# Layer 0 of a bidirectional GRU: transposed x kept on chip, h stored by ScalarE in one piece per step

## The chip, the cores and the metric

The kernel runs on one core of a Trainium2 chip. The metric is the device time of one execution in microseconds (us). Engines are TensorE (PE), VectorE (DVE), ScalarE (ACT), GpSimd (POOL) and SyncE (SP), which here only issues DMAs; DMAs issued by any of them run on the core's 16 DMA engines.

## The reference

A recommender model for a batch of 1024. The session part is a two-layer bidirectional GRU over 30 steps with 64 hidden units per direction:

```
sess = concat([emb_item[past_interactions_sess], emb_act[past_actions_sess]], axis=2)   # 1024 x 30 x 256
sess = bigru_layer(sess, wih0, whh0, bih0, bhh0)                                        # 1024 x 30 x 128
sess = bigru_layer(sess, wih1, whh1, bih1, bhh1)
pooled_sess = max(sess, axis=1)

def step(h, p):                       # p = x @ wih.T + bih, per direction
    r = sigmoid(p[:, :H] + h @ whh[:H].T + bhh[:H])
    z = sigmoid(p[:, H:2*H] + h @ whh[H:2*H].T + bhh[H:2*H])
    n = tanh(p[:, 2*H:] + r * (h @ whh[2*H:].T + bhh[2*H:]))
    h = (1 - z) * n + z * h
```

Beside it stand embeddings of single ids, the maximum over the embeddings of 10 past interactions (`pooled`), and products of these. All go through a batch norm, a dense layer of 1920 x 1852, a second batch norm with further features (the continuous ones and their squares among them), a dense layer of 256 and a sigmoid.

## The kernel before

The program is written by hand for each engine: every engine runs its own list in order and waits on semaphores. Data is kept transposed, features on partitions and the batch of 1024 in two chunks (c = 0, 1) of 512 columns. Both directions are computed together: step S takes x of time S for the forward and of time 29 - S for the backward direction, so the times (j, 29 - j) form pair j, and pair j serves steps j and 29 - j. A half-step N = 2S + c is one chunk of one step.

Layer 0 has two parts. In steps 0 to 13 x is still being fetched: GpSimd gathers rows of the item table, 128 rows per indirect DMA, 16 of them per pair in four quarters, into a ring of two pairs (`work`); TensorE transposes each quarter (L477) and ScalarE evacuates it (L707) into the tiles of that pair. From step 14 on, which uses the last pair, steps 15 to 29 use x in the reverse order of pairs.

Of the 15 transposed pairs (two tiles of 512 KB each) 9 stay on chip. Pairs 0 to 5 (`KEPT` = 6) are stored to DRAM by ScalarE (`store_pair`, L711, L712, tensor session_x_T) in steps 0 to 5, and SyncE loads them back (`load_x`, L294, L295) in steps 15 to 20 for steps 24 to 29.

For a half-step TensorE computes the x product (L492, L496), the product with a one-hot of the action (L501, L506) and the products with h (L518, L527); ScalarE computes the r gate (L716), the z gates (L719, L720) and the tanh (L729); VectorE does the rest (L949, L955, L957, L962) and writes the new h (L967). h has two buffers, so the h of step S overwrites that of step S - 2, and L967 waits until the store of the old one has landed.

SyncE's list per step of layer 0 is: two loads of action rows for step S + 4 (`load_actions`, L300, L301), then for each chunk a wait for the new h and two stores (`store_h`, L312 forward half, L314 backward half, 64 partitions of 2 KB), and in steps 15 to 20 two loads of x.

When the session's gathers are issued, GpSimd gathers the 10 columns of past interactions (`past_column`, into E slot 5 and then into the ring) and five features (into `E`, slots 0 to 4), 8 gathers each. VectorE takes the maximum of a past column at certain places of layer 0 (`past_max`, L975). After the last h TensorE transposes the features (L584), two engines evacuate them (L786, L1005), and layer 1 begins, for which SyncE loads h back from DRAM.

Of the kernel before, what the change touches and what calls it, by code (L numbers as in the profile page):

```python
# [13 lines left out]
P = 128  # L14
H = 64
T = 30
# [6 lines left out]
KEPT = 6  # L23
FROM_DRAM = T - KEPT
LOOP = 4
NPAST = 10
STATS_END = T // 2 + 7
# [6 lines left out]
SMALL = T + 4  # L34
# [19 lines left out]
def rec_kernel(nc, d, out):  # L54

    xT_dram = nc.dram_tensor("session_x_T", (T, P, B), F32, kind="Internal").ap()
# [4 lines left out]
    with ctx:  # L61
# [54 lines left out]
        with ExitStack() as gru:  # L116
            def gb(name, shape, dt=F32):
                return gru.enter_context(nc.sbuf_tensor(name, shape, dt))


            h = gb("h", [P, 2, C, CW])
            gb("unused", [P, 12 * P])
# [3 lines left out]
            work = gb("work", [P, 14 * B])  # L126

# [22 lines left out]
        kept = {8: (0, 1), 9: (2, 3), 10: (4, 5), 11: (7, 8), 12: (12, 13)}  # L150
        kept = {j: [XH[:, k, :] for k in tiles] for j, tiles in kept.items()}
        kept[6], kept[7] = [[xs[:, par, f, :] for f in range(2)] for par in range(2)]
        kept[13], kept[14] = xe_of[1], xe_of[0]

        def pair_x(j):

            return kept[j] if j >= KEPT else xe_of[j % 2]

        def step_x(S):

            j = T - 1 - S
            return pair_x(S if S < PAIRS else (j if j >= KEPT else PAIRS - 1 - (S - FROM_DRAM)))
# [17 lines left out]
        feat_rows = XH[:, 6, 0:B // 2].bitcast(BF16)  # L180
# [26 lines left out]
        s_xd = [sem(f"pair_x_stored{i}") for i in range(2)]  # L207
        s_xs = [sem(f"step_x_loaded{i}") for i in range(2)]
        s_xback = [sem(f"stored_x_back{i}") for i in range(KEPT)]
        s_ar = [sem(f"step_actions_loaded{i}") for i in range(4)]  # L210
# [6 lines left out]
        s_hs = [[sem(f"h{i}_stored{c}") for c in range(C)] for i in range(2)]  # L217
# [51 lines left out]
        def _(sp):  # L269
# [21 lines left out]
            def load_x(S):  # L291

                x = step_x(S)
                sp.dma_start(x[0], xT_dram[S]).then_inc(s_xback[S - FROM_DRAM], 16)  # L294
                sp.dma_start(x[1], xT_dram[T - 1 - S]).then_inc(s_xback[S - FROM_DRAM], 16)  # L295
# [12 lines left out]
            def store_h(S, to):  # L308
                for c in range(C):

                    sp.wait_ge(s_h, 2 * S + c + 3)
                    sp.dma_start(h0_dram[S, 0:H, c * CW:(c + 1) * CW], h[0:H, to, c, :])\  # L312
                        .then_inc(s_hs[1 - to][c], 16)
                    sp.dma_start(h0_dram[T - 1 - S, H:P, c * CW:(c + 1) * CW], h[H:P, to, c, :])\  # L314
                        .then_inc(s_hs[1 - to][c], 16)

            sp.wait_ge(s_small, 16)
            for S in range(2):
                load_actions(S)
# [8 lines left out]
            for S in range(2, 4):  # L328
                load_actions(S)
# [5 lines left out]
            for k in range(NS):  # L335
                sp.dma_start(feat_rows[32 * k:32 * k + 32, :], small_dram[T + k].partition_broadcast(32))\
                    .then_inc(s_frow, 16)

            sp.wait_ge(s_c2, 1)
# [5 lines left out]
            sp.dma_start(w2r[:, 2], d["w2"][:, MT]).then_inc(s_w2[2], 16)  # L345
            for S in range(T):
# [9 lines left out]
            for c in range(C):  # L356
                for i in range(2):
                    sp.wait_ge(s_hs[i][c], 16 * T + 1)
            load1(0, 0)
# [27 lines left out]
        def _(pool):  # L387
# [22 lines left out]


            at = T + NPAST
            for k, (slot, table) in enumerate(((G_ITEM, "emb_item"), (G_LAST, "emb_item"), (G_LCI, "emb_item"),
                                               (G_CITY, "emb_city"), (G_CP, "emb_cp"))):
                past_column(k + 1)
                for b in range(BT):
                    gather(E[:, slot, b, :], col(at + slot)[:, b:b + 1], d[table], s_fgath)
            for k in range(6, NPAST):
# [45 lines left out]
        def _(pe):  # L464
# [97 lines left out]
            for S in range(PAIRS, T):  # L562
                if S >= FROM_DRAM:
                    pe.wait_ge(s_xback[S - FROM_DRAM], 32)
                pe.wait_ge(s_oh, S + 1)
                for c in range(C):
                    x_product(0, c, S * 2 + c, step_x(S) if S >= FROM_DRAM else step_x(S)[::-1], S % 2)
# [132 lines left out]
        def _(act):  # L700
# [8 lines left out]
            def store_pair(j, par):  # L709
# [560 lines left out]
```

## Time and profile before

| | |
|---|---|
| median of 3 runs | 1203.54 us (1201.84 to 1208.61) |
| the profiled execution | 1215.17 us |
| its span, first to last instruction | 1213.4 us |
| PE busy in the span | 997.8 us, 82% |
| DVE busy | 680.1 us, 56% |
| ACT busy | 447.4 us, 37% |
| POOL busy | 465.5 us, 38% |
| granted TensorE clock, mean | 0.931 |

Times inside the program are counted from the span's start. Busy time doesn't count instructions that only issue a DMA on SP or ACT; those are marked SPq and ACTq in the rows. The landing of a DMA is the time from the start of its issue until its data is in place.

### The profile page before, as it was taken

What the parts mean: (1) busy time and instruction counts of PE and PEld (TensorE: products, weight loads), DVE (VectorE), ACT (ScalarE), POOL (GpSimd) and SP (SyncE); (2) the same over time, 40 slices, a digit from 0 to 9 for tenths busy, and PEclk for the clock granted to TensorE, in tenths of its full rate; (3) what the DMA queues carried; (4) which work ended last, traced back from release to release, by engine and by line L of the source; (5) the groups of instructions that cost most, each with busy time, mean ns of one, the idle gap of its engine ahead of it and who ended that gap; (6) DMA issues with size and microseconds to landing.
All of it is one profiled execution on the core that took longest, in us unless ns stands there. A gap on an engine that the chain in (4) does not pass through costs nothing.

```text
span 1213.4 us, 14318 instructions
## 1 busy us (share of the span) xinstructions
PE 997.8 (82%) x4955; PEld 443.7 (37%) x4970; DVE 680.1 (56%) x1105; ACT 447.4 (37%) x644; POOL 465.5 (38%) x414
## 2 busy tenths in 40 slices
PE   1676777877599645898679998799979999999996
PEld 0222222222122111224122222122247777777774
DVE  4133233442357323676999999998866434434342
ACT  0333233442344312354345565355652121212122
POOL 6777777777557776201950007910000000000000
PEclk9898888988899877899889999999989999999998
DMA  5999999999999999523113332133401212121110
GB/s 94 110 135 119 91 129 109 84 96 66 63 84 160 109 165 124 95 55 104 70 70 108 135 104 104 70 104 110 172 33 37 74 37 73 37 73 45 65 42 0
DMA packets 44984, 107.96 MB, mean 89 GB/s; under 512 B 13382, under 2 KB 16514, under 8 KB 44936
## 3 DMA queue, kind: packets, MB, share of 16 engines
q0 software_dynamic: 11520, 23.62, 30.7%
q1 hardware_dynamic: 31688, 77.40, 19.4%
q10 hardware_dynamic: 1728, 6.29, 1.3%
q8 instruction: 32, 0.52, 0.2%
q14 instruction: 16, 0.13, 0.0%
HBM read 85.05 MB, written 22.09 MB: 88 GB/s over the span
## 4 chain that ended last, share of the span: by engine, by line
PE 43%; POOL 14%; DVE 13%; DMA 12%; issue 11%; SPq 6%; ACT 1%; DVEq 1%; ACTq 0%
PE ps L619 19%; POOL work L391 14%; DMA work<-in_emb_item,ids_ok 9%; PE ps L492 6%; PE ps L649 4%; PE ps L518 3%; PE ps L527 3%; DMA layer_h_T<-h 3%; DVE work L962 3%; PE ps L496 3%; DVE work L957 3%; DVE work L949 2%; DVE XH L1016 2%; SPq L312 2%; DVE st L1030 2%
## 5 line engine op out<-in xcount | busy, mean ns | idle before, releaser
L391 POOL DMA_INDIRECT work<-in_emb_item,ids_ok x312 | 308.8, 990 | 139.5 <-issue 93.0
L518 PE MATMUL ps<-h,wh 64*64 64x512 f32 x960 | 142.9, 647 | 75.2 <-DVE h L967 75.2
L492 PE MATMUL ps<-work,wx 128*64 128x512 f32 x736 | 200.7, 671 | 1.6 <-ACT XH L786 1.6
L949 DVE SCALAR_TENSOR_TENSOR work<-ps,bhh,XH 128x512 f32<-128x512 f32 x60 | 45.0, 750 | 170.8 <-PE ps L527 111.1
L619 PE MATMUL ps<-x_hi,w_lo 128*128 128x512 f32 x330 | 131.6, 399 | 1.7 <-DVE w_lo L1073 1.7
L527 PE MATMUL ps<-h,wh 64*64 64x512 f32 x480 | 131.8, 628 | 0.0
L619 PE MATMUL ps<-x_hi,w_hi 128*128 128x512 f32 x330 | 129.3, 392 | 0.0
L619 PE MATMUL ps<-x_lo,w_hi 128*128 128x512 f32 x330 | 129.1, 391 | 0.0
L477 PE MATMUL ps<-ident,work 128*128 128x128 f32 x240 | 45.4, 319 | 97.3 <-DMA work<-in_emb_item,ids_ok 73.7
L496 PE MATMUL ps<-work,wx 128*64 128x512 f32 x368 | 99.4, 620 | 0.0
L492 PEld LDWEIGHTS ps<-work,wx 128*64 128x64 f32 x736 | 48.9, 149 | 131.6 <-issue 129.6
L846 ACT ACTIVATE h<-ps,b 128x512 f32<-128x512 f32 x30 | 20.5, 687 | 185.3 <-PE ps L625 150.7
L955 DVE TENSOR_TENSOR work<-work,ps 128x512 f32<-128x512 f32 x120 | 82.3, 686 | 3.8
L729 ACT ACTIVATE work<-work,bih 128x512 f32<-128x512 f32 x60 | 43.4, 723 | 109.7 <-DVE work L955 109.6
L518 PEld LDWEIGHTS ps<-h,wh 64*64 64x64 f32 x960 | 31.4, 137 | 135.8 <-DVE h L967 99.3
L967 DVE TENSOR_TENSOR h<-work,XH 128x512 f32<-128x512 f32 x60 | 41.6, 693 | 69.9 <-DMA layer_h_T<-h 68.2
L477 PEld LDWEIGHTS ps<-ident,work 128*128 128x128 f32 x240 | 29.0, 157 | 137.9 <-DMA work<-in_emb_item,ids_ok 97.9
L962 DVE SCALAR_TENSOR_TENSOR XH<-XH 128x512 f32<-128x512 f32 x60 | 41.5, 691 | 66.0 <-ACT XH L729 65.9
L729 ACT ACTIVATE XH<-work,bih 128x512 f32<-128x512 f32 x60 | 43.1, 718 | 93.7 <-DVE work L955 93.6
L707 ACT ACTIVATE work<-ps 128x512 f32<-128x512 f32 x40 | 23.9, 598 | 123.3 <-PE ps L477 104.5
L1080 DVE BATCH_NORM_STATS2 st<-h 128x6 f32<-128x512 f32 x30 | 20.7, 692 | 86.8 <-ACT h L846 85.1
L619 PEld LDWEIGHTS ps<-x_hi,w_lo 128*128 128x128 f32 x330 | 62.4, 189 | 18.4 <-issue 3.6
(158 smaller groups left out, 1503.1 us busy)
## 6 DMA issues: line engine op xcount, KB each, us to landing
work<-layer_h_T SPq DMA_DIRECT2D x60, 512.0 KB, 3.9
layer_h_T<-h SPq DMA_DIRECT2D x120, 128.0 KB, 16.3
w1r<-in_w SPq DMA_DIRECT2D x16, 960.0 KB, 4.9
session_x_T<-work ACTq DMA_DIRECT2D x12, 512.0 KB, 20.9
work<-in_emb_item,ids_ok POOLq DMA_INDIRECT x312, 13.2
XH<-session_x_T SPq DMA_DIRECT2D x8, 512.0 KB, 28.6
act_rows<-small_ids SPq DMA_DIRECT2D x60, 64.0 KB, 13.5
w2r<-in_w SPq DMA_DIRECT2D x17, 128.0 KB, 2.1
```

Of the source, the lines that this page charges most:

```text
L391: pool.indirect_dma_start(dst, None, table, bass.IndirectOffsetOnAxis(ap=idx.bitcast(U32), axis=0)).then_inc(done, 16)
L477: last = nc.tensor.transpose(ps_t[:, k * P:(k + 1) * P], ring[:, par, f, 4 * half + k, :], ident[:])
L492: nc.tensor.matmul(ps_rz[bank][rows, c, :], wx[l][:, f, gate, :], x[f][:, cols], start=True, stop=False, skip_group_check=True)
L496: last = nc.tensor.matmul(ps_xn[f * H:(f + 1) * H, c, :], wx[l][:, f, 2, :], x[f][:, cols], start=True, stop=(l == 1), skip_group_check=True)
L518: last = nc.tensor.matmul(ps_rz[bank][rows, c, :], wh[l][f * H:(f + 1) * H, 0, gate * H:(gate + 1) * H], h[f * H:(f + 1) * H, old, c, :], ...
L527: last = nc.tensor.matmul(ps_hn(c, own)[rows, :], wh[l][rows, 1, rows], h[rows, old, c, :], start=True, stop=True, skip_group_check=True)
L619: nc.tensor.matmul(bank, w[:, par, k, :], x[:, k, cols], start=(k == 0 and w is w_lo), stop=False, skip_group_check=True)
L649: last = nc.tensor.matmul(ps[:, 2 * m2 + half, :], w[:, m2 * P:(m2 + 1) * P], x[:, half * CW:(half + 1) * CW], start=(start and w is w2_lo ...
L729: nc.scalar.activation(n[l][:, c, :], t_buf[:, c, :], ACT.Tanh, bias=bih[:, l, 2:3]).then_inc(s_n, 1)
L949: V.scalar_tensor_tensor(t_buf[:, c, :], ps_hn(c, own), bhh[:, l, 2:3], r[l][:, c, :], ALU.add, ALU.mult)\
L955: V.tensor_tensor(t_buf[:, c, :], t_buf[:, c, :], ps_xn[:, c, :], ALU.add).then_inc(s_t2, 1)
L962: V.scalar_tensor_tensor(n[l][:, c, :], z[l][:, c, :], 1.0, n[l][:, c, :], ALU.subtract, ALU.mult)\
```

## The change

All 15 transposed pairs now have tiles on chip (`pair_tiles`): idle space beside h (`spare`), one new tile, the tile `other`, the buffer of dense weights w1r, tiles of XH, and slots 0 to 3 of `E`. The tensor session_x_T, its stores and its loads are gone. Since pairs 11 and 12 are in `E` slots 0 to 3, GpSimd waits for the products of step 18 before it gathers the first feature; three past columns now go ahead of that wait, and features and past columns alternate behind it. `past_max` stands after steps 16, 17, 18, 21, 23, 25, 27 instead of 15, 17, 19, 21, 23, 25, 27; the last two stay.

h of both chunks of a step is stored by two DMAs of 64 partitions x 4 KB, which ScalarE issues: in steps 1 to 13 for the step before, after the gates of chunk 0; from step 14 on ahead of the tanh of chunk 0 of the next step. One semaphore per buffer of h replaces one per buffer and chunk. The ids of actions are stored twice in DRAM, once in reverse order, so that two steps' rows are one contiguous run, and SyncE loads them every second step, 32 partitions x 4 KB each.

The tile `other` is cleared, and its rows are loaded, only after layer 0; the square of the continuous features is taken in layer 1 beside the square root.

```diff
+        pair_tiles = ((spare[:, 0:B], last_tile[:]), (xt[13], other[:]), (w1_tiles[0], w1_tiles[1]), (w1_tiles[2], xt[14]),
+                      (xt[0], xt[1]), (xt[2], xt[3]), (xs[:, 0, 0, :], xs[:, 0, 1, :]), (xs[:, 1, 0, :], xs[:, 1, 1, :]),
+                      (xt[4], xt[5]), (xt[6], xt[7]), (xt[8], xt[12]), (e_tiles[0], e_tiles[1]),
+                      (e_tiles[2], e_tiles[3]), xe_of[0], xe_of[1])
         def pair_x(j):
 
-            return kept[j] if j >= KEPT else xe_of[j % 2]
...
+            return pair_tiles[j]
...
             def load_actions(S):
 
-                slot = S % 4
-                sp.dma_start(act_rows[0:32, slot, :], small_dram[S].partition_broadcast(32)).then_inc(s_ar[slot], 16)
-                sp.dma_start(act_rows[64:96, slot, :], small_dram[T - 1 - S].partition_broadcast(32))\
-                    .then_inc(s_ar[slot], 16)
+                slot = S // 2 % 2
+                sp.dma_start(act_rows[0:32, 2 * slot:2 * slot + 2, :].rearrange("p s b -> p (s b)"),
+                             small_rows(S).partition_broadcast(32)).then_inc(s_ar[slot], 16)
+                sp.dma_start(act_rows[64:96, 2 * slot:2 * slot + 2, :].rearrange("p s b -> p (s b)"),
+                             small_rows(T + S).partition_broadcast(32)).then_inc(s_ar[slot], 16)
...
             for S in range(T):
-                if S + 4 < T:
-                    sp.wait_ge(s_oh, S + 1)
-                    load_actions(S + 4)
-                store_h(S, (S + 1) % 2)
-                if S == PAIRS:
-                    for i in range(2):
-                        sp.wait_ge(s_xd[i], 32 * (KEPT // 2) + 1)
-                if PAIRS <= S < PAIRS + KEPT:
-                    load_x(S - PAIRS + FROM_DRAM)
+                if S % 2 and S + 3 < T:
+                    sp.wait_ge(s_oh, S + 1)
+                    load_actions(S + 3)
+            for i in range(2):
+                sp.wait_ge(s_hs[i], 16 * T + 1)
+            load1(0, 0)
+            sp.wait_ge(s_c2, 1)
+            sp.dma_start(other[R_CONT:R_CONT + N_CONT, :], d["cont_T"]).then_inc(s_oth, 16)
...
+            for k in range(1, 4):
+                past_column(k)
+            pool.wait_ge(s_px, 2 + 2 * (PAIRS + 4))
+            feature(G_ITEM, "emb_item")
+            past_column(4)
+            feature(G_LAST, "emb_item")
+            past_column(5)
+            feature(G_LCI, "emb_item")
+            past_column(6)
+            feature(G_CITY, "emb_city")
+            past_column(7)
+            feature(G_CP, "emb_cp")
+            for k in range(8, NPAST):
                 past_column(k)
...
+            def store_h(S):
+
+                to = (S + 1) % 2
+                act.wait_ge(s_h, 2 * S + 4)
+                act.dma_start(h0_dram[S, 0:H, :], h[0:H, to].rearrange("p c b -> p (c b)")).then_inc(s_hs[1 - to], 16)
+                act.dma_start(h0_dram[T - 1 - S, H:P, :], h[H:P, to].rearrange("p c b -> p (c b)"))\
+                    .then_inc(s_hs[1 - to], 16)
...
-            chain_steps(0, OWN // 2, T // 2 - 1)
-            last_steps(0, T // 2)
+            for N in range(2 * OWN, 2 * T):
+                if N % 2 == 0:
+                    store_h(N // 2 - 1)
+                turn(0, N % 2, N, N == 2 * T - 1)
+            store_h(T - 1)
...
-                if S >= OWN and S % 2:
-                    past_max((S - OWN) // 2 + 1)
+                if S in PAST_AT:
+                    past_max(PAST_AT.index(S) + 1)
```

The order of instructions on three engines shows it. First ScalarE before, a half-step of layer 0 from step 14 on: the r gate and the two z gates of one chunk, its tanh, then the r gate of the other chunk.

```order
L716 ACTIVATE XH<-ps,brz 128x512 [waits rz_product]
L719 ACTIVATE XH<-ps,brz 64x512
L720 ACTIVATE XH<-ps,brz 64x512
L729 ACTIVATE XH<-work,bih 128x512 [waits n_argument]
L716 ACTIVATE XH<-ps,brz 128x512 [waits rz_product]
```

The same after, a half-step of chunk 0:

```order
L695 ACTIVATE XH<-ps,brz 128x512 [waits rz_product]
L698 ACTIVATE XH<-ps,brz 64x512
L699 ACTIVATE XH<-ps,brz 64x512
L718 DMA layer_h_T<-h 64x1024 [waits h_new]
L719 DMA layer_h_T<-h 64x1024
L708 ACTIVATE XH<-work,bih 128x512 [waits n_argument]
L695 ACTIVATE XH<-ps,brz 128x512 [waits rz_product]
```

The two stores moved in between the second z gate and the tanh, and the first waits for the new h of the step before.

SyncE before, one of the steps 15 to 20 (act_rows are the action rows, session_x_T the stored x; the two pairs of stores are the two chunks):

```order
L300 DMA act_rows<-small_ids 32x1024 [waits onehot_built]
L301 DMA act_rows<-small_ids 32x1024
L312 DMA layer_h_T<-h 64x512 [waits h_new]
L314 DMA layer_h_T<-h 64x512
L312 DMA layer_h_T<-h 64x512 [waits h_new]
L314 DMA layer_h_T<-h 64x512
L294 DMA work<-session_x_T 128x1024 [waits pair_x_stored1,pair_x_stored0]
L295 DMA work<-session_x_T 128x1024
```

SyncE after: the last action load of layer 0, and directly behind it the first loads of layer 1:

```order
L289 DMA act_rows<-small_ids 32x2048 [waits onehot_built]
L291 DMA act_rows<-small_ids 32x2048
L295 DMA work<-layer_h_T 128x1024 [waits h1_stored,h0_stored]
L296 DMA work<-layer_h_T 128x1024
L331 DMA other<-in_cont_T 20x1024 [waits cont_squared]
```

Stores of h and loads of x are gone from SyncE's list, and an action load covers two steps.

GpSimd before, from the first gather behind the session's on (E are the tiles of past columns and features, work is the ring):

```order
L391 DMA E<-in_emb_item,ids_ok 128x128 x8
L391 DMA work<-in_emb_item,ids_ok 128x128 [waits quarter_transposed]
L391 DMA work<-in_emb_item,ids_ok 128x128 x7
L391 DMA E<-in_emb_item,ids_ok 128x128 x8
L391 DMA work<-in_emb_item,ids_ok 128x128 x8
```

And after:

```order
L367 DMA E<-in_emb_item,ids_ok 128x128 x8
L367 DMA work<-in_emb_item,ids_ok 128x128 [waits quarter_transposed]
L367 DMA work<-in_emb_item,ids_ok 128x128 x23
L367 DMA E<-in_emb_item,ids_ok 128x128 [waits input_products_done]
L367 DMA E<-in_emb_item,ids_ok 128x128 x7
L367 DMA work<-in_emb_item,ids_ok 128x128 x8
L367 DMA E<-in_emb_item,ids_ok 128x128 x8
L367 DMA work<-in_emb_item,ids_ok 128x128 [waits past_column_pooled]
```

The wait for input_products_done is new; it stands before all five features and past columns 4 to 9.

## Rows read from the trace of the kernel before

**Rows 1.** Timeline from 558 us: start, duration, engine, line, operation, what ended the wait.

```profile
559.59 0.69 DVE L967 TENSOR_TENSOR h<-work,XH 128x512 f32<-128x512 f32 x1
560.43 6.87 PE L584 MATMUL ps<-ident,E 128*128 128x128 f32 x48 [4.02 <-DVE h L967]
```

**Rows 2.** All gathers into the ring (line 391), then DMA times of line 391.

```profile
L391 POOL DMA_INDIRECT work<-in_emb_item,ids_ok x312: 940/946/1557, 5.1 to 512.5; - x156
...
DMA to landing us min/median/max: 3.6/13.8/31.8
```

**Rows 3.** GpSimd's timeline from 311 us: its first two gathers behind the session's.

```profile
313.80 0.95 POOL L391 DMA_INDIRECT E<-in_emb_item,ids_ok  x1 [0.30 <-issue]
315.05 0.94 POOL L391 DMA_INDIRECT E<-in_emb_item,ids_ok  x1 [0.31 <-issue]
```

**Rows 4.** TensorE's timeline from 339 us: last quarter transposed, then products with h.

```profile
339.74 0.66 PE L477 MATMUL ps<-ident,work 128*128 128x128 f32 x4 [0.84 <-DMA work<-in_emb_item,ids_ok]
340.32 1.09 PE L518 MATMUL ps<-h,wh 64*64 64x512 f32 x8
```

**Rows 5.** DMA times of line 391, between 200 and 300 us.

```profile
DMA to landing us min/median/max: 8.2/12.4/23.0
```

**Rows 6.** Timeline of all engines from 519 us, one step at full pace.

```profile
522.06 1.22 DVE L975 TENSOR_TENSOR E<-E,work 128x1024 f32<-128x1024 f32 x1
...
524.18 1.22 PE L518 MATMUL ps<-h,wh 64*64 64x512 f32 x8
...
526.90 0.68 ACT L720 ACTIVATE XH<-ps,brz 64x512 f32<-64x512 f32 x1
527.89 0.72 ACT L729 ACTIVATE XH<-work,bih 128x512 f32<-128x512 f32 x1 [0.31 <-DVE work L955]
...
529.45 0.69 DVE L967 TENSOR_TENSOR h<-work,XH 128x512 f32<-128x512 f32 x1
...
534.17 1.22 PE L518 MATMUL ps<-h,wh 64*64 64x512 f32 x8
```

**Rows 7.** Line 518 by stretch: us, PE, PEld busy (count), clock, DMA share, GB/s.

```profile
340.00:390.00 50.00, 12.11 (x80) 4.01 (x80) 1.00 0.97 130
390.00:500.00 110.00, 17.26 (x88) 4.06 (x88) 0.79 0.90 127
```

**Rows 8.** Waits of VectorE, 390 to 500 us: total us, count, longest.

```profile
DVE h L967 <- DMA layer_h_T<-h: 68.2, 9, 18.7
```

**Rows 9.** Chain of waits, 380 to 500 us: start and duration of each piece.

```profile
389.54 0.25 SPq L312
...
460.38 35.75 DMA layer_h_T<-h
```

**Rows 10.** Issues of h's stores, 390 to 470 us: min/median/max ns, first to last.

```profile
L314 SPq DMA_DIRECT2D layer_h_T<-h x10: 1228/2119/3397, 389.8 to 464.0; - x10
L312 SPq DMA_DIRECT2D layer_h_T<-h x9: 1374/1634/4203, 392.7 to 462.4; - x9
```

**Rows 11.** The page's DMA queues: packets, MB, share of 16 engines' span.

```profile
q10 hardware_dynamic: 1728, 6.29, 1.3%
```

**Rows 12.** Issues of x's stores by ScalarE, whole span: min/median/max ns.

```profile
L711 ACTq DMA_DIRECT2D session_x_T<-work x6: 338/346/393, 49.0 to 153.2; - x6
L712 ACTq DMA_DIRECT2D session_x_T<-work x6: 345/1242/3640, 49.6 to 153.5; - x6
```

**Rows 13.** DMA times of h's stores, 500 to 562 us.

```profile
DMA to landing us min/median/max: 2.3/2.4/2.8
```

**Rows 14.** DMA times of h's stores, 200 to 300 us.

```profile
DMA to landing us min/median/max: 9.3/16.1/20.9
```

**Rows 15.** DMA queues between 390 and 470 us: packets, MB, share.

```profile
q1 hardware_dynamic: 3035, 7.28, 28.2%
```

**Rows 16.** GpSimd's timeline: two gathers into the ring, 103 gathers apart.

```profile
340.67 0.94 POOL L391 DMA_INDIRECT work<-in_emb_item,ids_ok  x1 [16.67 <-PE ps L477]
...
478.01 0.95 POOL L391 DMA_INDIRECT work<-in_emb_item,ids_ok  x1 [0.30 <-issue]
```

**Rows 17.** ScalarE's timeline from 40 us: the square of the continuous features.

```profile
47.16 1.05 ACT L736 ACTIVATE other<-other 20x1024 f32<-20x1024 f32 x1 [12.92 <-DMA bout<-in_bout]
```

More of the change, by code:

```diff
@@ L206, in rec_kernel @@
         s_ev = sem("quarter_evacuated")
-        s_xd = [sem(f"pair_x_stored{i}") for i in range(2)]
         s_xs = [sem(f"step_x_loaded{i}") for i in range(2)]
-        s_xback = [sem(f"stored_x_back{i}") for i in range(KEPT)]
-        s_ar = [sem(f"step_actions_loaded{i}") for i in range(4)]
+        s_ar = [sem(f"two_steps_actions_loaded{i}") for i in range(2)]
         s_oh = sem("onehot_built")
@@ L216, in rec_kernel @@
                                       sem("h_new"))
-        s_hs = [[sem(f"h{i}_stored{c}") for c in range(C)] for i in range(2)]
+        s_hs = [sem(f"h{i}_stored") for i in range(2)]
         s_max = sem("session_max")
@@ L306, in load1, with small_rows @@
                 sp.dma_start(xs[:, par, 1, :], h0_dram[T - 1 - S]).then_inc(s_xs[par], 16)
[L308 to L315, printed above, removed]
+            def small_rows(k):
+                return small_dram[k:k + 2].rearrange("s b -> (s b)")
             sp.wait_ge(s_small, 16)
-            for S in range(2):
-                load_actions(S)
+            load_actions(0)
             sp.wait_ge(s_tabps, 2)
@@ L327, in _ @@
                         .then_inc(s_parts, 16)
-            for S in range(2, 4):
-                load_actions(S)
+            load_actions(2)
             sp.wait_ge(s_embp, 1)
@@ L335, in _ @@
             for k in range(NS):
-                sp.dma_start(feat_rows[32 * k:32 * k + 32, :], small_dram[T + k].partition_broadcast(32))\
+                sp.dma_start(feat_rows[32 * k:32 * k + 32, :], small_dram[2 * T + k].partition_broadcast(32))\
                     .then_inc(s_frow, 16)
+            sp.dma_start(w2r[:, 2], d["w2"][:, MT]).then_inc(s_w2[2], 16)
+            for S in range(T):
+                if S % 2 and S + 3 < T:
[4 more added lines that the diff above has]
+            load1(0, 0)
             sp.wait_ge(s_c2, 1)
@@ L409, in past_column, with feature @@
                     gather(ring[:, k % 4 // 2, k % 2, b, :], col(T + k)[:, b:b + 1], d["emb_item"], s_fring[k % 4])
[L412 to L415, printed above, removed]
+            def feature(slot, table):
                 for b in range(BT):
-                    gather(E[:, slot, b, :], col(at + slot)[:, b:b + 1], d[table], s_fgath)
-            for k in range(6, NPAST):
+                    gather(E[:, slot, b, :], col(T + NPAST + slot)[:, b:b + 1], d[table], s_fgath)
+            for k in range(1, 4):
[11 more added lines that the diff above has]
+            for k in range(8, NPAST):
                 past_column(k)
@@ L733, in _, with step_and_evacuations @@
                 evacuate(0, q, pair_x(0))
-            act.wait_ge(s_oth, 80)
-            nc.scalar.activation(other[R_CONT2:R_CONT2 + N_CONT, :], other[R_CONT2:R_CONT2 + N_CONT, :],
-                                 ACT.Square).then_inc(s_c2, 1)
-            def step_and_evacuations(S, u, x, x_next, w_stored=None, store=True):
+            def store_h(S):
[4 more added lines that the diff above has]
+                    .then_inc(s_hs[1 - to], 16)
+            def step_and_evacuations(S):
+                x, x_next = pair_x(S), pair_x(S + 1)
+                if S == 2:
+                    act.wait_ge(s_embt, 16 * NS)
                 evacuate(S, 3, x)
-                if store:
-                    store_pair(S, u)
                 gates(0, 0, S * 2)
-                if w_stored is not None:
-                    act.wait_ge(s_xd[1 - u], w_stored)
+                if S:
+                    store_h(S - 1)
                 evacuate(S + 1, 0, x_next)
@@ L751, in step_and_evacuations @@
                 new(0, 1, S * 2 + 1)
-            with act.Fori(0, LOOP // 2) as i:
-                for u in range(2):
-                    step_and_evacuations(i * 2 + u, u, pair_x(u), pair_x(1 - u), (i + u) * 32 + 1)
-            for S in range(LOOP, OWN):
-                last_store = min((S + 1) // 2, KEPT // 2)
-                step_and_evacuations(S, S % 2, pair_x(S), pair_x(S + 1), 32 * last_store + 1, S < KEPT)
+            for S in range(OWN):
+                step_and_evacuations(S)
             evacuate(OWN, 3, pair_x(OWN))
@@ L892, in _ @@
             V.memset(emb_n[:], 0.0)
-            V.memset(other[:], 0.0).then_inc(s_c2, 1)
             V.memset(ones[:], 1.0)
@@ L1006, in _ @@
                     .then_inc(s_fe[1], 1)
-            for c in range(C):
-                for i in range(2):
-                    dve.wait_ge(s_hs[i][c], 16 * T + 1)
+            V.memset(other[:], 0.0).then_inc(s_c2, 1)
+            for i in range(2):
+                dve.wait_ge(s_hs[i], 16 * T + 1)
             V.memset(h[:, 0], 0.0).then_inc(s_h, 2)
```

61 lines of the change are left out of this document (20 added, 41 removed).

## The prediction

> **What bounds the kernel now.** I read the stages first, then the chain of waits, then the queues. The change touches layer 0 alone, which ends when the last h is written (559.59 + 0.69 = 560.28 us) and TensorE starts on the features at 560.43 us [rows 1]. It has two parts.
>
> Until step 14 the gathers set the time. GpSimd issues the 240 session gathers without a wait from 5.1 us [rows 2] to 313.80 us [rows 3], 1.286 us each, and the last quarter of x is transposed only at 339.74 us [rows 4], because the DMA engines are behind: gathers land 8.2 to 23.0 us after issue [rows 5].
>
> From step 14 on no gather is needed for x, and TensorE could run at its own pace: products with h of the same chunk start at 524.18 and 534.17 us [rows 6], 9.99 us for a step, 4.995 for a half-step (one chunk). A half-step shows 8 matmuls of line 518. So 340 to 390 us did 10 half-steps in 50 us, the full pace, but 390 to 500 us did 88/8 = 11 in 110 us, at a clock of 0.79 [rows 7]. That stretch loses 110 - 11 x 4.995 = 55 us. VectorE waits there 68.2 us in 9 waits, each before it overwrites h, for the store of the old h [rows 8]. The chain says why the stores are late: from 389.54 to 460.38 us it is 33 pieces of SyncE issuing one DMA after the other, then 35.75 us until one store has landed [rows 9]. SyncE has 8 issues per step there (4 stores of h, 2 action rows, 2 loads of x back from DRAM), at medians of 1.6 and 2.1 us for the stores [rows 10]: some 15 us per step where the pace is 10.
>
> **What the change does, part by part.**
>
> *Loads of x back (12 of 512 KB) and stores of x (12).* Both go, and no wait takes their place: the new tiles are other SBUF. With the action rows taken two steps at a time SyncE keeps 1 issue per step, 2 us against 10. The ceiling follows: from the product of half-step 28 at 340.32 us [rows 4] the last of 32 starts 31 x 4.995 = 154.8 us later and its h is written 530.14 - 524.18 = 5.96 us after that [rows 6], at 501.1 us against 560.28: 59 us.
>
> *DMA time freed early.* The x stores took 1.3% of 16 engines' span [rows 11], 15.8 us, all before 185 us. What is left of it at 313 us is at most the least landing of a gather between 200 and 300 us, 8.2, less the least of all, 3.6 [rows 2, 5]: 0 to 4.6 us, of which I take 4, as GpSimd keeps the engines near full.
>
> *h stored by ScalarE, both chunks at once.* ScalarE issues them between its z gate (end 527.58 us) and its tanh (527.89) [rows 6]. The nearest row for an issue is that of its x stores, 0.35 us and then 1.24 (0.34 to 3.64) [rows 12]; I take 1.6 us per step. It delays the tanh and so h, which is written by 530.14 us and read by TensorE at 534.17 us [rows 6]: 4.0 us of cover, so 0. Behind the issue stand the tanh and the next r gate, and TensorE and VectorE wait for those; without the cover 1.6 us per step would be 26 us over 16 steps. The Trainium skill (Perfetto Trace Analysis, DMA Instruction — HWDGE) says that the profiled time of such an issue begins with a wait for the descriptor generator, which its two issuing engines share. SyncE's rows of 1.6 and 2.1 us [rows 10] agree; by them the issue is 3.7 us, still under the cover.
>
> *The landing of h.* Chunk 0 used to have two steps from its own store to its overwriting; now it has from the z gate to the h of the next step but one, 539.44 - 527.58 = 11.9 us, and with the 4.0 us of cover 15.9. Bounds: 2.3 to 2.8 us where no gather runs [rows 13], 9.3 to 20.9 (median 16.1) beside gathers [rows 14]. A step that waits takes (landing + 4.3)/2: 0.69 us for h and 3.4 until the next z gate lie between. At 20.9 + 0.5 that is 12.9 us instead of 10.0. I expect landings under 15.9 on most steps, because in 390 to 470 us the loads of x were over half of queue 1's 7.28 MB [rows 15], and GpSimd now pauses before step 18. I take 4 us in steps 14 to 18, 0 to 46 in all. The Trainium skill (DMA: Bandwidth & Descriptors, Rules for kernel authors) says that spreading DMAs over issuing engines brings no bandwidth, as all use the same 16 engines, and saves only issue time. By it the median of 16.1 would stand, a step would take 10.5 us, and the result would be some 1164 us.
>
> *The gate of GpSimd.* This is the new price. Tiles E 0 to 3 now hold x of pairs 11 and 12, so GpSimd waits after past column 3 until the products of step 18 are done: 340.32 - 4 + 4 + 9 x 4.995 = 385.3 us. Then 11 groups of 8 gathers are left, 88 x 1.286 = 113 us (110 at the 1.25 us between neighbours in [rows 3]; 117 at the 1.33 of 340.67 to 478.01 us, 103 gathers later [rows 16]). The last issue is at 498, past column 8's at 488 us; it lands 12.4 us later [rows 5] at 500.5. Its maximum (1.22 us) stands on VectorE ahead of the last two cells, which take 523.28 to 530.14 = 6.9 us after such a maximum [rows 6]: h is complete at 508.6 us. Past column 9 is in at 512, behind five other transposes. The earlier maxima are due 36 us after the gate and then every 20 us; their columns land 33 us after it and then every 20.6, so they fit by 1 to 3 us, and what they miss is the same lateness of GpSimd, not another one.
>
> *The rest.* The square of the continuous features moves from the start to layer 1's chain, 1.05 us [rows 17]. The loads of `other` now stand before SyncE's second load of layer 1 and could delay step 31 by 0 to 2 us. Together 2.
>
> **Sum.** 560.3 - 508.6 - 2 = 50 us. The profiled execution took 1215.17 us, 1.77 around its span of 1213.4; 11.6 more than the median of the runs, 1203.54. Where those 11.6 lie is not shown; if in the stalls, the gain is smaller. I take 3 off: 47 us, 1157 us.
>
> **Rivals.**
>
> A. *GpSimd's tail is longer.* The gate 6 us later, 1.33 us per gather, a landing of 23.0 us: h complete at about 530 us, gain 30 - 4, 1177 us. For it: 23.0 was seen [rows 5]. Against: the queue starts empty at the gate.
>
> B. *The landing of h paces layer 0.* At 21.4 us every step takes 12.9 us, 46 us more than the pace: gain 13, 1190 us. For it: 20.9 us beside gathers [rows 14]. Against: those stores shared SyncE's queue with action rows.
>
> C. *ScalarE becomes what SyncE was*, so the change doesn't do what it says. With the longest issues of [rows 10], 4.2 + 3.4 us, 3.6 us per step exceed the cover, 57 us: 1203 us. Against: ScalarE's x stores averaged far less beside the same gathers [rows 12].
>
> D. *Slower.* The same wait as in B, but with the landing midway between 20.9 and 35.75 us [rows 9, 14], 28.3: 16.3 us per step, 261 us from 340 where before took 220, 1244 us. It decides from a landing of 23.2 us, at which 16 steps take 220 us. Against: 35.75 needed a SyncE queue that was 70 us behind.
>
> **How the numbers follow.** Forecast 0.58 (its own range 1143 to 1170: a landing of 8.2 us, 1.25 us per gather, no stall in steps 14 to 18 and none of the 3 us taken off at one end, two thirds of A at the other), A 0.17, B 0.13, C 0.05, D 0.07. The range 1143 to 1188 takes in the forecast, A and part of B. About 0.5%, 6 us, is what a measurement of this kernel can tell from no change. Faster 0.87 (forecast, A, nearly all of B), same 0.06 (C and the edge of B), slower 0.07 (D).
>
> **What would show it.** Right: no SyncE chain after 390 us; half-steps of 5.0 us from about 336 us on; GpSimd idle for some 10 us before 385 us and then issuing until about 498; VectorE's longest wait of layer 0's end at past column 8; features starting near 508 us. Wrong: VectorE waiting for stores of h between 390 and 500 us (B, D), ScalarE's issues over 4 us per step (C), gathers still landing after 515 us (A).

## The result and the profile after

The changed kernel took 1156.64 us (median of 4 runs, 1153.72 to 1156.90), the kernel before 1202.84 us (1201.84 to 1208.61) beside it: a ratio of 0.9596, 95% interval 0.9567 to 0.9626. In the later sets, beside the experiments, the kernel before took 1215.0 to 1216.6 us (medians of four sets, on three chips) and the changed one 1155.69 us (0.9514, 0.9479 to 0.9549) and 1157.77 us (0.9533, 0.9507 to 0.9558). So the gain is 46 us in the first set and 57 to 60 in the others, because before differs between the sets and after does not. Two executions, one of before (1361.72 us) and one of x_also_stored (1462.24 us), ran in a slower state at a granted clock of 0.73 and 0.65, and no median or ratio here includes them.

The profiled execution of after took 1156.9 us, its span 1155.1. First the timeline around the end of x's arrival, to be read against [rows 4] (start, duration, engine, line, operation):

```profile
329.37 0.66 PE L463 MATMUL ps<-ident,work 128*128 128x128 f32 x4 [0.55 <-DMA work<-in_emb_item,ids_ok]
329.96 1.09 PE L504 MATMUL ps<-h,wh 64*64 64x512 f32 x8
```

The last quarter of x is transposed at 329.37 us, before at 339.74: 10.4 us earlier. The gathers between 200 and 300 us land earlier too, against [rows 5]:

```profile
DMA to landing us min/median/max: 2.5/6.4/12.2
```

Then the stretch that stalled. By engine, stretch by stretch (us, then busy time and count of PE, PEld, DVE, ACT and POOL, the clock, the DMA engines' share, GB/s; PEld is TensorE's loading of weights), and VectorE's waits in 330 to 500 us (total, times, longest), against [rows 7, 8]:

```profile
0.00:330.00 330.00, 219.66 (x1104) 75.26 (x1104) 115.69 (x198) 111.19 (x173) 242.22 (x252) 0.89 0.84 83
330.00:375.00 45.00, 45.00 (x275) 13.67 (x278) 32.78 (x50) 25.38 (x37) 24.76 (x24) 1.00 0.84 113
375.00:500.00 125.00, 112.42 (x676) 33.68 (x669) 90.92 (x137) 63.40 (x93) 94.76 (x88) 0.97 0.88 101
```

```profile
DVE work L933 <- PE ps L513: 26.9, 24, 5.4
DVE XH L946 <- ACT XH L708: 8.0, 19, 1.8
DVE E L959 <- DMA work<-in_emb_item,ids_ok: 7.3, 2, 7.1
DVE h L951 <- DMA layer_h_T<-h: 4.9, 3, 3.7
```

TensorE's clock was 0.79 between 390 and 500 us before and is 0.97 from 375 to 500 us. The 68.2 us of waiting for stores of h have become 4.9, and the longest single wait of this profile is the 7.1 us for past column 8. GpSimd's own list has these places (idle time before an instruction and its releaser in brackets):

```profile
375.39 1.45 POOL L367 DMA_INDIRECT E<-in_emb_item,ids_ok  x1 [13.33 <-PE ps L492]
...
485.27 0.94 POOL L367 DMA_INDIRECT work<-in_emb_item,ids_ok  x1 [0.30 <-issue]
...
495.35 1.32 POOL L367 DMA_INDIRECT work<-in_emb_item,ids_ok  x1 [0.30 <-issue]
```

The gate opens at 375.39 us, past column 8 is issued until 485.27, the last gather at 495.35. The end of layer 0, against [rows 1, 6]:

```profile
491.75 1.22 DVE L959 TENSOR_TENSOR E<-E,work 128x1024 f32<-128x1024 f32 x1 [7.12 <-DMA work<-in_emb_item,ids_ok]
...
498.84 0.69 DVE L951 TENSOR_TENSOR h<-work,XH 128x512 f32<-128x512 f32 x1
499.68 8.08 PE L568 MATMUL ps<-ident,E 128*128 128x128 f32 x48 [10.93 <-DVE h L951]
```

h is complete at 499.53 us, 60.75 us earlier than before. The rest takes 1155.1 - 499.53 = 655.6 us, where it took 1213.4 - 560.28 = 653.1.

### The profile page after: what moved, and what is told of

It reads as the page before. It is cut to its first block, busy times and chain, and to the rows that moved or that the text cites. A ratio compares the mean times of both kernels' runs of the same rounds, so it can differ in the third digit from the quotient of the medians.

```text
span 1155.1 us, 14070 instructions
## 1 busy us (share of the span) xinstructions
PE 980.1 (85%) x4955; PEld 442.0 (38%) x4970; DVE 679.6 (59%) x1101; ACT 446.5 (39%) x644; POOL 467.9 (41%) x414
## 4 chain that ended last, share of the span: by engine, by line
PE 42%; POOL 25%; issue 14%; DVE 13%; DMA 4%; ACT 1%; DVEq 1%; ACTq 0%
POOL work L367 21%; PE ps L603 20%; PE ps L478 6%; DMA work<-in_emb_item,ids_ok 4%; POOL E L367 4%; PE ps L633 4%; PE ps L504 3%; DVE work L933 3%; DVE work L946 3%; DVE work L941 3%; PE ps L482 2%; PE ps L513 2%; DVE XH L999 2%; DVE st L1013 2%; PE ps L609 2%
## 5 line engine op out<-in xcount | busy, mean ns | idle before, releaser
L504 PE MATMUL ps<-h,wh 64*64 64x512 f32 x960 | 136.4, 616 | 33.6 <-DVE h L951 33.5
L478 PE MATMUL ps<-work,wx 128*64 128x512 f32 x608 | 157.7, 642 | 1.6 <-ACT XH L770 1.6
L513 PE MATMUL ps<-h,wh 64*64 64x512 f32 x480 | 124.7, 597 | 0.0
L946 DVE SCALAR_TENSOR_TENSOR XH<-XH 128x512 f32<-128x512 f32 x60 | 41.6, 693 | 70.4 <-ACT XH L708 70.1
L478 PEld LDWEIGHTS ps<-work,wx 128*64 128x64 f32 x608 | 39.0, 143 | 108.6 <-issue 106.6
L482 PE MATMUL ps<-work,wx 128*64 128x512 f32 x304 | 79.9, 604 | 0.0
L603 PEld LDWEIGHTS ps<-x_hi,w_hi 128*128 128x128 f32 x330 | 62.4, 189 | 13.4
L603 PEld LDWEIGHTS ps<-x_lo,w_hi 128*128 128x128 f32 x330 | 62.6, 190 | 12.6
L478 PE MATMUL ps<-XH,wx 128*64 128x512 f32 x192 | 62.8, 686 | 0.0
```

The lines of the kernel that those rows point to most:

```text
L478: nc.tensor.matmul(ps_rz[bank][rows, c, :], wx[l][:, f, gate, :], x[f][:, cols], start=True, stop=False, skip_group_check=True)
L482: last = nc.tensor.matmul(ps_xn[f * H:(f + 1) * H, c, :], wx[l][:, f, 2, :], x[f][:, cols], start=True, stop=(l == 1), skip_group_check=True)
L504: last = nc.tensor.matmul(ps_rz[bank][rows, c, :], wh[l][f * H:(f + 1) * H, 0, gate * H:(gate + 1) * H], h[f * H:(f + 1) * H, old, c, :], ...
L513: last = nc.tensor.matmul(ps_hn(c, own)[rows, :], wh[l][rows, 1, rows], h[rows, old, c, :], start=True, stop=True, skip_group_check=True)
L603: nc.tensor.matmul(bank, w[:, par, k, :], x[:, k, cols], start=(k == 0 and w is w_lo), stop=False, skip_group_check=True)
L946: V.scalar_tensor_tensor(n[l][:, c, :], z[l][:, c, :], 1.0, n[l][:, c, :], ALU.subtract, ALU.mult)\
```

## The experiments

Two theories of the stall are to be told apart. **Number of issues**, the prediction's: SyncE has 8 issues per step and gets through them too slowly. **DMA time**, the rival: the DMA engines have more to do than they can, so transfers land late, and the long issues are a symptom of that.

**before_again.** The kernel before once more, for a second profile.

> The kernel before, unchanged, for a second profile. The profiled execution of before took 1215.17 us, 12.3 above the median of its runs. If the excess lies in the stall of 390 to 500 us, a profile near 1203 shows layer 0 ending near 548 us instead of 560.28 and VectorE's wait for stores of h shorter by as much; if it is spread, layer 0 ends within 4 us of 560 and the rest of the program is shorter too.

It took 1218.06 us, layer 0 ends at 560.86 us. No execution near 1203 us was profiled, so where the 12 us lie by which the profiled one exceeds its median stays open.

**x_kept_only.** Of the change only the tiles for x (with the gate and order of GpSimd that they need). SyncE's loop is that of before without the loads of x:

```diff
-                if S % 2 and S + 3 < T:
-                    sp.wait_ge(s_oh, S + 1)
-                    load_actions(S + 3)
+                if S + 4 < T:
+                    sp.wait_ge(s_oh, S + 1)
+                    load_actions(S + 4)
+                store_h(S, (S + 1) % 2)
```

> x on chip as in after, but h stored by SyncE in four pieces per step and action rows each step, as in before. Theory (SyncE's serial issuing was the stall): 6 issues per step of some 1.9 us, 11.4 us against a pace of 10, so some 1.4 us per step are lost over 14 steps and the last maximum comes no earlier than that: 1165 to 1185 us. Rival (the bytes of the x loads on the DMA engines were the stall): they are gone, so 1155 to 1160 us.

It took 1155.23 us, ratio 0.9500 (0.9460 to 0.9541): the whole gain. SyncE's issues of h between 390 and 470 us (ns min/median/max), against [rows 10]:

```profile
L301 SPq DMA_DIRECT2D layer_h_T<-h x15: 466/472/3289, 391.4 to 467.5; - x15
L303 SPq DMA_DIRECT2D layer_h_T<-h x15: 596/607/4151, 391.9 to 468.2; - x15
```

Six issues per step, as many stores as before, and their medians are 0.47 and 0.61 us, not 1.6 and 2.1. The duration that the prediction multiplied by 8 was no property of SyncE or of a store of h.

**h_on_scalar_only.** The other part alone: before, with h of both chunks stored by ScalarE. Beside `store_h` and the semaphores of after, SyncE's loop changes to:

```diff
-                store_h(S, (S + 1) % 2)
+                if PAIRS <= S < PAIRS + KEPT:
+                    sp.wait_ge(s_h, 2 * S + 4)
```

> before with one part of the change alone: h of both chunks stored at once by ScalarE; x still goes to DRAM and back, action rows each step, GpSimd without the new gate. Theory (SyncE's serial issuing): 4 issues per step of some 1.9 us are under the pace of 10, the stall of 390 to 500 us shrinks from 55 us to under 15: 1155 to 1170 us. Rival (bytes of the x loads): DMA engines stay near full, stores of h land late all the same: 1190 to 1203 us.

1193.45 us, ratio 0.9800 (0.9757 to 0.9843): the rival's number, though with some 23 us of gain. The profile is of the slowest of its six executions, 1200.84 us; its layer 0 ends at 543.89 us, 16 us before that of the profile of before. VectorE's waits from 390 to 500 us, the issues of h's stores by ScalarE and their landings there, and the pieces in the chain of 380 to 545 us that are such landings:

```profile
DVE h L966 <- DMA layer_h_T<-h: 37.3, 6, 11.7
```

```profile
L733 ACTq DMA_DIRECT2D layer_h_T<-h x8: 473/473/481, 393.8 to 494.6; - x8
L734 ACTq DMA_DIRECT2D layer_h_T<-h x8: 1824/2649/4039, 394.3 to 495.1; - x8
```

```profile
DMA to landing us min/median/max: 7.0/17.6/25.1
```

```profile
384.35 19.14 DMA layer_h_T<-h
...
408.48 24.03 DMA layer_h_T<-h
...
437.50 22.55 DMA layer_h_T<-h
...
465.04 25.10 DMA layer_h_T<-h
```

No store of h stands behind SyncE's list here, and still the second issue of a step takes 2.6 us and the stores of this chain land 19 to 25 us after their issue. From one issue to the next in this chain are 24.13, 29.02 and 27.54 us, each the landing and 4.99 us, for two steps: this is rival B's mechanism, with its 4.3 us measured as 4.99. VectorE's wait has shrunk from 68.2 to 37.3 us, so taking the stores out of SyncE's list does help while x is loaded back; it does not remove the stall.

**small_loads_added.** x_kept_only with two more DMAs per step where before loads x, of 128 pieces of 8 bytes:

```diff
+                if PAIRS <= S < PAIRS + 6:
+                    for k in (2 * (S - PAIRS), 2 * (S - PAIRS) + 1):
+                        sp.dma_start(pad[:, 2 * k:2 * k + 2], d["bn1"][:, 0, 0:2]).then_inc(s_pad, 16)
```

> x_kept_only with two more DMAs on SyncE in each of steps 15 to 20, at the place where before loads x, of 128 pieces each as there, but of 8 bytes a piece instead of 4 KB. SyncE has its 8 issues per step again and none of the bytes. Theory, number of issues (SyncE's list is too long for a step): stores of h late again, 1190 us or more. Theory, DMA time (long issues and late stores both come from the loads' time on the DMA engines): issue times stay near the 0.5 to 0.6 us of x_kept_only, 1154 to 1162 us.

1157.32 us, 0.9518 (0.9481 to 0.9555): 8 issues per step again, and no stall. The added issues, over the whole span, and SyncE's issues of h in that stretch (355 to 406 us):

```profile
L342 SPq DMA_DIRECT2D pad<-in_bn x12: 438/518/923, 355.9 to 405.6; - x12
```

```profile
L303 SPq DMA_DIRECT2D layer_h_T<-h x11: 466/472/688, 354.5 to 403.6; - x11
L305 SPq DMA_DIRECT2D layer_h_T<-h x11: 597/598/1308, 355.2 to 404.1; - x11
```

VectorE's first wait for a store of h comes only at 450 us, and all such waits together are 9.5 us.

**before_spread_rows.** before, with the ids of the gathers scaled into the table. The gathered rows are others than the reference's:

```diff
-                last = V.tensor_scalar(ids_ok[:, a:b], ids_neg[:, a:b], 0.0, float(v - 1), ALU.max, ALU.min)
+                last = V.tensor_scalar(ids_ok[:, a:b], ids_neg[:, a:b], 0.125, float(v - 1), ALU.mult, ALU.min)
```

> before, with every id of the gathers multiplied by 1/8 and only then limited to its table. This changes the computation: other rows are gathered. Of the ids of most item columns 86 to 90% lie beyond the table, so that the reference's limit sends them all to the last row; scaled, they spread over the table. Issues, queues, bytes and waits stay those of before, x goes to DRAM and back, and SyncE has its 8 issues per step. Theory (time on the DMA engines was the stall): gathers of one repeated row are what fills the engines, about 1.3 us of all 16 engines per gather where the columns within the table take 0.4 to 0.8; spread, the last quarter of x is transposed near 318 us instead of 340, stores of h land within 12 us, the waits of VectorE for them are under 15 us together, 1130 to 1165 us. Theory (number of issues on SyncE): the stall stays, only the arrival is earlier, 1185 to 1200 us. If repeated rows do not matter to the DMA engines: 1203 to 1220 us, as before.

1136.03 us, 0.9354 (0.9301 to 0.9407): faster than the change, with x going to DRAM and back and 8 issues per step. The queues on the page, first before, then this kernel (packets, MB, share of 16 engines' span):

```profile
q0 software_dynamic: 11520, 23.62, 30.7%
q1 hardware_dynamic: 31688, 77.40, 19.4%
```

```profile
q1 hardware_dynamic: 31688, 77.40, 21.8%
q0 software_dynamic: 11520, 23.62, 8.0%
```

The same packets and bytes. GpSimd's 360 gathers (q0) took 30.7% of 1213.4 us, 372 us of all 16 engines or 1.03 us each, and now take 8.0% of 1134.8, 91 us or 0.25 us each. SyncE's issues of h from 370 to 450 us, and the landings of the loads of x:

```profile
L312 SPq DMA_DIRECT2D layer_h_T<-h x15: 466/467/472, 369.7 to 448.3; - x15
L314 SPq DMA_DIRECT2D layer_h_T<-h x15: 591/597/605, 370.2 to 448.8; - x15
```

```profile
DMA to landing us min/median/max: 4.6/5.5/6.8
```

In 335 to 390 us, the stretch in which this run loads x back, the two medians are 0.47 and 0.60 us as well, with the DMA engines busy for 0.70 of 330 to 390 us. VectorE waits for no store of h. With room on the DMA engines SyncE's list of before is no obstacle: the number of issues alone does not make the stall. The same list is too long only where each issue is long, and that is where the DMA engines have more to do than they can.

**x_also_stored.** after, with the 12 stores of x put back on ScalarE:

```diff
+                if S < 6:
+                    store_pair(S, x)
```

> after, with the 12 stores of x by ScalarE in steps 0 to 5 put back (nothing reads them). It prices the DMA time freed early: the last quarter of x was transposed 10.4 us earlier in after, where the prediction had 4 (0 to 4.6). If the x stores account for all of it, the last transposition comes near 340 us and the run takes 1165 to 1168; if the rest comes from larger stores of h and fewer action loads, near 334 us and 1159 to 1162.

1168.62 us, 0.9617 (0.9572 to 0.9663), 13 us more than after in the same set. The last quarter of x on TensorE, and the landings of the gathers between 200 and 300 us:

```profile
341.53 0.66 PE L465 MATMUL ps<-ident,work 128*128 128x128 f32 x4 [0.97 <-DMA work<-in_emb_item,ids_ok]
```

```profile
DMA to landing us min/median/max: 12.8/16.0/20.2
```

341.53 us is where before had it (339.74): the stores of x, done by 185 us, cost all of the 10 us at 340. The DMA engines of after are busy for 0.48 of 190 to 210 us and 0.55 of 240 to 250; with the stores of x they are busy for 0.95 and 0.93, and in before for 0.94 and 0.90. So a backlog is still there long after the stores are done.

**h_on_sync.** after, with its two stores per step on SyncE:

```diff
+                store_h(S)
```

> after with its two stores of h per step (both chunks at once) issued by SyncE instead of ScalarE, each as soon as both chunks are written. If the issuing engine does not matter, as the variants so far say, 1153 to 1158 us like after; if ScalarE's issues or their place behind the z gate cost something, 2 to 8 us less, with fewer waits of VectorE for stores of h.

1154.17 us, 0.9503 (0.9476 to 0.9529), beside 1157.77 for after in the same set: the intervals overlap, so the issuing engine makes no difference that can be measured.

**Three attempts at the last 9 us.** TensorE's pace from 329.96 us gives h at 490.8 (31 x 4.995 + 5.96 us later); after has it at 499.53.

past4_first gathers past column 4 ahead of the gate:

```diff
-            for k in range(1, 4):
+            for k in range(1, 5):
                 past_column(k)
             pool.wait_ge(s_px, 2 + 2 * (PAIRS + 4))
             feature(G_ITEM, "emb_item")
-            past_column(4)
```

> after, with past column 4 gathered ahead of the new gate instead of behind the first feature. If GpSimd's tail behind the gate sets the end of layer 0, its 8 gathers fill the 13.3 us in which GpSimd waits, past column 8 is in some 11 us earlier, near 480 us, and the last h is bound by TensorE's own pace instead, near 491 us in place of 499.5: 1147 to 1150 us. Rival (the tail is set by the backlog of the DMA engines, which takes up what GpSimd gains): 1154 to 1158 us.

1157.89 us, 0.9528 (0.9485 to 0.9572), no gain. GpSimd's wait at the gate is 2.6 us and VectorE waits for no past column, but in 330 to 500 us:

```profile
DVE h L950 <- DMA layer_h_T<-h: 10.7, 4, 5.8
```

best_try is past4_first with h stored per chunk by SyncE as well, and with another order behind the gate (of its edit against past4_first, the order):

```diff
             feature(G_ITEM, "emb_item")
-            feature(G_LAST, "emb_item")
+            feature(G_CITY, "emb_city")
             past_column(5)
-            feature(G_LCI, "emb_item")
+            feature(G_LAST, "emb_item")
             past_column(6)
-            feature(G_CITY, "emb_city")
-            past_column(7)
             feature(G_CP, "emb_cp")
+            past_column(7)
+            feature(G_LCI, "emb_item")
```

> after with h stored by SyncE per chunk, as before (a store starts as soon as its chunk is written), past column 4 ahead of the gate, and features and past columns behind it in an order that spreads the columns whose gathers the DMA engines serve slowly. In past4_first the time gained at the tail was lost to waits for stores of h (10.7 us). If stores per chunk take those waits away, TensorE's pace is all that is left and h is complete near 491 us: 1146 to 1150 us. If landings stay above a chunk's cover, 1153 to 1158.

1155.80 us, 0.9514 (0.9479 to 0.9548). No wait for h is left, and the one for past column 8 is back:

```profile
DVE E L957 <- DMA work<-in_emb_item,ids_ok: 8.4, 2, 7.5
```

max_at_end takes that maximum behind the last h (and has yet another order behind the gate):

```diff
-                if N == N_LAST - 2:
-                    past_max(NPAST - 2)
-            past_max(NPAST - 1)
+            for k in range(NPAST - 2, NPAST):
+                past_max(k)
```

> best_try with two edits: the features and past columns behind the gate in an order that leaves the gathers which the DMA engines serve slowly in shorter stretches, and the maximum of past column 8 taken behind the last h, beside that of past column 9, instead of ahead of the last two cells. In best_try VectorE had no wait for a store of h and its only long wait was 7.5 us for past column 8. Theory (that maximum's place on VectorE is the last thing between layer 0 and TensorE's pace): h complete at about 491 us, no wait of VectorE over 2 us before it, 1146 to 1150 us. Rival (the columns land so late that layer 1 waits for them instead): features start near 491 but the sixth waits, 1152 to 1156 us.

1156.18 us, 0.9515 (0.9494 to 0.9537). VectorE now waits for past column 7, whose maximum it takes at 477.38 us, TensorE behind it for the one-hot that VectorE builds next, and the DMA engines are busy for 0.95 of 330 to 490 us (the waits of DVE and of PE, and the stretch as above):

```profile
DVE E L956 <- DMA work<-in_emb_item,ids_ok: 6.3, 2, 4.6
```

```profile
477.38 1.22 DVE L956 TENSOR_TENSOR E<-E,work 128x1024 f32<-128x1024 f32 x1 [4.64 <-DMA work<-in_emb_item,ids_ok]
```

```profile
PE ps L487 <- DVE onehot L923: 5.2, 2, 4.8
```

```profile
330.00:490.00 160.00, 154.76 (x918) 46.50 (x912) 117.02 (x176) 85.17 (x124) 120.71 (x112) 0.98 0.95 107
```

**after_again and after_third.** after itself, unchanged, beside the variants:

> after, unchanged, so that its variants stand beside it on one chip. 1150 to 1160 us; a second profile with h of layer 0 complete within 3 us of 499.5.

> after, unchanged, beside the two above on one chip: 1150 to 1160 us.

1155.69 and 1157.77 us. In these two profiles VectorE waits longer for stores of h in 330 to 500 us, 8.9 and 8.8 us in all, and only 2.3 and 1.3 us for past column 8, which still comes last. So the stores of h are close behind past column 8 as what ends layer 0. The three attempts and these two profiles have h complete at 496.5 to 499.9 us. In each attempt what came earlier was lost to another wait for a transfer, with DMA engines that are nearly full, and none of the variants beats after by more than the measurement can tell.

## Why the prediction was right, and where it was not

The time was met, 1156.64 against 1157. The cause that the prediction gave for the stall was wrong, and that the number came out this close is luck: two errors of 8 to 9 us cancelled.

**What bounds the kernel: wrong.** The step that failed is "SyncE has 8 issues per step there [...] some 15 us per step where the pace is 10". The rows that it read were true, but an issue takes that long only where the DMA engines have more to do than they can: it is 0.47 and 0.61 us with the same stores on the same engine in x_kept_only, 0.47 and 0.60 with all 8 issues per step in before_spread_rows. Between 390 and 470 us (packets, MB, share) x_kept_only has

```profile
q0 software_dynamic: 1840, 3.78, 79.2%
q1 hardware_dynamic: 2760, 4.37, 15.0%
```

that is 79% for gathers and 15% for stores of h and action rows, 94% together. (All queues keep the engines busy for 0.95 of this stretch here and for 0.97 in before, so the busy share itself hardly tells the two apart.) The loads of x are 12 x 512 KB = 6.29 MB; at the 7.28 MB in 28.2% of 80 us of [rows 15] they are 19.5 us of all engines, in six steps of 10 us another 32.5%. An estimate from these rows: 127% of what the engines can do, an excess of some 16 us in six steps. By the page's queues the loads cost more (q1 has 19.4% of 1213.4 us in before and 18.0% of 1152.5 in x_kept_only, 28 us less), and the excess is some 24 us. How the rest of the 55 us divides between SyncE's long issues in a row and waits for single landings is not shown; the chain of before goes through both, that of h_on_scalar_only through landings alone. The forecast survived because its ceiling was taken from TensorE's pace, and because the change removes the bytes whichever theory holds.

The prediction let the Trainium skill (Perfetto Trace Analysis, DMA Instruction — HWDGE) explain the long issues by the lock on the shared descriptor generator. The same section says that DMA engines may begin before all descriptors are generated, particularly when more are generated than fit in the buffer. That an issue then lasts until the engines make room would agree with 1.6 us in before and 0.47 in before_spread_rows at the same list; no run here looks at the buffer itself.

**The ceiling and TensorE's pace: right.** From 340.32 us it gave 501.1; from the 329.96 us of after the same sum gives 490.8. The products with h of after start every 4.99 us from 334.80 to 444.62 us.

**"DMA time freed early", 4 us (0 to 4.6): measured 10.4.** The mis-sized term. Its bound took the least landing of one gather in 100 us for the backlog; x_also_stored shows that the stores of x account for all 10.4.

**ScalarE's issues, 1.6 us per step, hidden: right in sum.** They took 0.47 + 0.61 us in the median. Three of the second ones took 2.95 to 4.09 us between 431 and 459 us. With x kept on chip the move is worth nothing that can be measured (x_kept_only, h_on_sync), while alone it gave some 23 us (h_on_scalar_only); the prediction did not take its two parts apart. The Trainium skill's rule that it quoted (DMA: Bandwidth & Descriptors, Rules for kernel authors: spreading DMAs over engines only saves issue time) agrees: the bulk of the gain needs the bytes gone, 1193.45 us with the issues moved and the bytes left, 1155.23 with the bytes gone and the issues left.

**The landing of h, 4 us in steps 14 to 18: measured 0.5 there.** VectorE's 4.9 us of waiting for stores of h are 0.52 us at 345.59, 3.67 at 450.37 and 0.70 at 469.01 us, and the last two lie in steps 25 and 27, where the prediction has none. Past column 8 came later still, so they cost nothing here. In the two later profiles of after the waits in steps 14 to 18 are 2.4 and 1.7 us.

**The gate: right as a place, 9.9 us earlier** (375.39 against 385.3). Of these, 6.4 us come from the time freed early (10.4 instead of 4) and 3.5 from the waiting in steps 14 to 18 (0.5 instead of 4); in the prediction's sum these two terms had cancelled. Behind the gate a gather took (495.35 - 375.39)/87 = 1.379 us, not 1.286, and the last issue of past column 8 came 109.9 us behind it, not 102.7, which is 7 us more; its landing (485.27 to 491.75, 6.5 us) was 6 us shorter than the 12.4 used. Past column 8 did end layer 0, at 491.75 instead of 500.5, and h was complete 7.8 us later, where 1.22 + 6.9 = 8.1 were forecast. (Past column 9 "in at 512" should read 510 or 511 by the prediction's own terms; nothing in its sum rests on that.)

**The rest, 2 us: measured 2.45** (655.57 - 653.12). What it is made of was not read from the trace.

**The sum.** Predicted 50 us against the profiled execution, measured 1215.17 - 1156.9 = 58.3. Predicted 3 us for what that execution lies above the median, measured 12.3. 50 - 3 = 47 and 58.3 - 12.3 = 46 agree by cancellation; in the later sets the gain was 57 to 60, near the end of the forecast's own range (1203.54 - 1143 = 60.5).

**The rivals.** A, C and D did not come. B was the live one: with the loads of x left in, its mechanism holds h_on_scalar_only at 1193 us.

## What to carry to other kernels

A long issue on a DMA-issuing engine does not say that the list is too long. Compare the same issue at a time, or in a run, in which the DMA engines have room (here 0.47 us against 1.6) before multiplying its duration by a count. The busy share alone does not show an excess (0.95 without the stall, 0.97 with it). Add up the shares of all queues over the stretch that stalls, and ask what the sum would be at the pace you want; above 100% what helps most is to take time off the DMA engines, whether by fewer bytes (some 60 us here) or by gathers that cost less (before_spread_rows). Moving issues to another engine gave some 23 us here while the engines were overfull and nothing measurable once they were not. If the forecast of a change rests on a ceiling from another engine, it can be met for a wrong reason, so test each half of the change alone.

## What the runs showed of the hardware

**Gathers of one repeated row are slow.** In most item columns 86 to 90% of the ids lie beyond the table and are limited to its last row. With ids spread, the same 360 gathers of 128 rows x 512 bytes took 0.25 us of all engines instead of 1.03. This, not the bytes, fills the DMA engines in this kernel: spread ids alone gave 1136 us. The tables were not tried apart, nor was one repeated row against few different ones.

**A gather's issue is longer when VectorE is busy.** Until 330 us 252 gathers of after kept GpSimd busy for 242.22 us, 0.961 each; from 375 us 88 took 94.76, 1.077 each (stretches above). VectorE is busy for 35% of the first stretch and 73% of the other. Two long ones, with the writes of h beside them:

```profile
335.14 0.69 DVE L951 TENSOR_TENSOR h<-work,XH 128x512 f32<-128x512 f32 x1
335.30 1.35 POOL L367 DMA_INDIRECT work<-in_emb_item,ids_ok  x1 [0.30 <-issue]
...
339.46 1.40 POOL L367 DMA_INDIRECT work<-in_emb_item,ids_ok  x1 [0.30 <-issue]
...
340.07 0.69 DVE L951 TENSOR_TENSOR h<-work,XH 128x512 f32<-128x512 f32 x1
```

They end 0.82 and 0.10 us after the write of h does, and 33 of the 45 gathers of after over 1.15 us end within 0.04 us of 0.82 or 0.09 us behind such a write. Eleven of the other twelve end 0.81 or 0.82 us behind another VectorE instruction with two SBUF inputs (L941, L946 or L959). The Trainium skill (SBUF — State Buffer, Who interferes with whom) says that a VectorE instruction with two SBUF inputs contends with a GpSimd instruction that reads SBUF, and that the shared port pair is an exclusive lock. The write of h has two SBUF inputs, and these ends agree. Whether GpSimd's pace recovers without those instructions was not tried.

**The kernel before differs between sets of runs** (1202.84 us in the first, 1215.0 to 1216.6 in the later ones, on three chips), the changed one does not (1155.69 to 1157.77). No profile shows which part of the kernel before differs.
